# Epsilon and shift of a layer norm computed on GpSimd and not on DVE, in the recurrence layer of a four-layer kernel

### What is the reference?

```python
x = x + linear_attention(_layernorm(x), ...)
x = x + ffn(_layernorm(x), ...)
x = x + mamba(_layernorm(x), ...)      # the recurrence
x = x + ffn(_layernorm(x), ...)

def _layernorm(x, axis=-1, eps=1e-05):
    m = jnp.mean(x, axis=axis, keepdims=True)
    v = jnp.var(x, axis=axis, keepdims=True)
    return (x - m) / jnp.sqrt(v + eps)

# mamba: D_INNER 256, D_STATE 16
    xz = x @ W_in
    xc, z = jnp.split(xz, 2, axis=-1)
    xc = silu(depthwise_causal_conv(xc, conv_w, 4 taps) + conv_b)
    B_ssm = (xc @ W_xproj)[..., D_STATE:]
    delta = softplus(xc @ W_dt + b_dt)
    deltaA = exp(delta[..., None] * A)
    dx = delta * xc
    # for each position t:
        s = deltaA_t * s + dx_t[:, :, None] * B_t[:, None, :]
        y = einsum('bdn,bn->bd', s, B_t) + Dp * x_t
    return (y * silu(z)) @ W_out
```

### What does the change do?

In the recurrence layer the three helpers `vector_var` and `vector_shift` (on DVE) and `gpsimd_inverse` (on GpSimd) are replaced by `gpsimd_rstd`, which the class `Front` had already and which another layer uses. It computes var + epsilon, -mean, the power -0.5 and the shift (-mean * rstd) on GpSimd, one after the other. DVE keeps the statistics. The call stands where `gpsimd_inverse` stood, at pass 5.

```diff
--- before.py
+++ after.py
@@ -148,26 +148,6 @@
         pool.wait_ge(self.rstd_ready, u + 1)
         nc.gpsimd.tensor_tensor(self.shift[:], self.neg_mean[:], self.rstd[:],
                                 ALU.mult).then_inc(self.shift_ready, 1)
-
-    def vector_var(self, dve, u):
-
-        dve.wait_ge(self.mean_ready, u + 1)
-        after(dve, self.rstd_ready, u)
-        self.nc.vector.tensor_scalar_add(self.var_eps[:], self.mean_var[:, :, 1], LN_EPS).then_inc(self.eps_ready, 1)
-
-    def gpsimd_inverse(self, pool, u):
-
-        pool.wait_ge(self.eps_ready, u + 1)
-        after(pool, self.xn_ready, u)
-        after(pool, self.shift_ready, u)
-        self.nc.gpsimd.tensor_tensor(self.rstd[:], self.var_eps[:], self.consts["neg_half"][:],
-                                     ALU.pow).then_inc(self.rstd_ready, 1)
-
-    def vector_shift(self, dve, u):
-
-        dve.wait_ge(self.rstd_ready, u + 1)
-        self.nc.vector.scalar_tensor_tensor(self.shift[:], self.mean_var[:, :, 0], -1.0, self.rstd[:], ALU.mult,
-                                            ALU.mult).then_inc(self.shift_ready, 1)
 
     def scalar_normalise(self, act, u):
 
@@ -935,8 +915,8 @@
         def _(pool):
             nc.gpsimd.memset(b_diag[:, 0, 0, :], 0.0)
             nc.gpsimd.memset(xt[:, :, 0:TAPS - 1], 0.0).then_inc(zeros_ready, 1)
-            front.gpsimd_inverse(pool, 0)
-            front.gpsimd_inverse(pool, 1)
+            front.gpsimd_rstd(pool, 0)
+            front.gpsimd_rstd(pool, 1)
 
             def take_dx(u):
 
@@ -969,7 +949,7 @@
                         elif u + 1 < NU:
                             drive(u + 1, d - NI)
                     if k == 5 and u + 2 < NU:
-                        front.gpsimd_inverse(pool, u + 2)
+                        front.gpsimd_rstd(pool, u + 2)
                     if k == 11 and u + 1 < NU:
                         take_dx(u + 1)
                     if k in READS:
@@ -978,10 +958,7 @@
         @block.vector
         def _(dve):
             front.vector_stats(dve, 0)
-            front.vector_var(dve, 0)
-            front.vector_shift(dve, 0)
             front.vector_stats(dve, 1)
-            front.vector_var(dve, 1)
             weights.await_on(dve)
             nc.vector.memset(decay[:, :, :, 0:1], 0.0).then_inc(decay_zeroed, 1)
             for h in range(DI):
@@ -989,7 +966,6 @@
             for t in range(TAPS):
                 op = nc.vector.tensor_tensor(w_tap[:, t, :], w_in[:, 0:DI * P], conv_w[:, t, :], ALU.mult)
             op.then_inc(w_tap_ready, 1)
-            front.vector_shift(dve, 1)
 
             def drive(u, k):
                 h, j = divmod(k, NJ)
@@ -1033,10 +1009,6 @@
                     scan(u, k)
                     if k == 3 and u + 2 < NU:
                         front.vector_stats(dve, u + 2)
-                    if k == 4 and u + 2 < NU:
-                        front.vector_var(dve, u + 2)
-                    if k == 7 and u + 2 < NU:
-                        front.vector_shift(dve, u + 2)
             take_y(NU - 1, 1)
 
         @block.tensor
```

### What did one profiled run look like?

How to read it: one execution, slowest core, us unless ns; L and a number is a source line. 1 busy time by engine, 2 the same in 40 slices (tenths; PEclk the granted TensorE clock), 3 DMA queues, 4 the chain that set the end, 5 groups by cost and what they waited for, 6 DMA issues and landing times. The chain is left out here.

```text
span 1246.5 us, 21180 instructions
## 1 busy us (share of the span) xinstructions
PE 1049.5 (84%) x6848; PEld 716.2 (57%) x6848; DVE 1122.5 (90%) x1659; ACT 903.2 (72%) x1637; POOL 1036.8 (83%) x724
## 2 busy tenths in 40 slices
PE   5998999959688888988889888888898888877598
PEld 3666666747544555655646556556465565555466
DVE  4999999979719999999999999999999999999688
ACT  3444444449558688897988888979888889786495
POOL 5888888859426978989989889899898898999696
PEclk9999999969889899999999999999999999997889
DMA  5000000000042232331432333314323333140002
GB/s 188 1 1 0 0 0 0 1 1 2 34 137 74 97 91 99 119 87 69 120 87 102 91 99 119 88 69 120 86 103 89 101 120 87 69 120 35 1 35 102
DMA packets 86076, 88.58 MB, mean 71 GB/s; under 512 B 69472, under 2 KB 70240, under 8 KB 77664
## 3 DMA queue, kind: packets, MB, share of 16 engines
q1 hardware_dynamic: 85984, 87.41, 22.2%
HBM read 81.63 MB, written 6.03 MB: 70 GB/s over the span
## 5 line engine op out<-in xcount | busy, mean ns | idle before, releaser
L1322 ACT ACTIVATE mamba_decay<-mamba_delta,mamba_a_neg 128x510 f32<-128x510 f32 x512 | 350.1, 692 | 77.9 <-DVE mamba_quads L1011 57.1
L1011 DVE TENSOR_TENSOR_SCAN mamba_states<-mamba_decay,mamba_states 128x512 f32<-128x512 f32 x320 | 368.5, 1201 | 22.8 <-ACT mamba_decay L1322 18.6
L958 POOL TENSOR_TENSOR mamba_states<-mamba_states,mamba_b_all 128x1024 f32<-128x1024 f32 x160 | 377.5, 2390 | 5.0 <-DVE mamba_states L1011 4.9
L952 POOL TENSOR_TENSOR mamba_quads<-mamba_dx,mamba_b_all 128x1024 f32<-128x1024 f32 x96 | 228.1, 2401 | 76.8 <-PE mamba_ps_st L1122 75.1
L1011 DVE TENSOR_TENSOR_SCAN mamba_quads<-mamba_decay,mamba_quads 128x512 f32<-128x512 f32 x192 | 223.9, 1208 | 3.6 <-ACT mamba_decay L1322 2.0
L999 DVE TENSOR_TENSOR mamba_states<-mamba_ps_dx,mamba_b_all 128x1024 f32<-128x1024 f32 x128 | 154.0, 1203 | 29.7 <-DMA mamba_b_all<-b_rows 29.7
L1048 PE MATMUL mamba_ps_y<-ident,mamba_states 128*128 128x128 f32 x1280 | 174.2, 282 | 7.3 <-POOL mamba_states L958 7.3
L1048 PEld LDWEIGHTS mamba_ps_y<-ident,mamba_states 128*128 128x128 f32 x1280 | 143.1, 143 | 46.4 <-issue 34.0
L1122 PE MATMUL mamba_ps_st<-ident,mamba_quads 128*128 128x128 f32 x768 | 120.6, 280 | 58.2 <-ACT mamba_lifted_st L1314 55.3
L645 PE MATMUL att_ps_sum<-att_kv,att_triangle 128*128 128x288 f32 x512 | 142.3, 410 | 18.0 <-POOL att_kv L515 17.2
L1122 PEld LDWEIGHTS mamba_ps_st<-ident,mamba_quads 128*128 128x128 f32 x768 | 87.3, 143 | 117.5 <-issue 64.9
(11 more groups left out here) (141 smaller groups left out, 1896.7 us busy)
## 6 DMA issues: line engine op xcount, KB each, us to landing
mamba_b_all<-b_rows SPq DMA_DIRECT2D x64, 1024.0 KB, 4.6
mamba_b_diag<-b_diagonals SPq DMA_DIRECT2D x32, 256.0 KB, 2.8
out_x<-x_res SPq DMA_DIRECT2D x16, 256.0 KB, 2.0
x_res<-in_x SPq DMA_DIRECT2D x1, 3584.0 KB, 13.7
b_diagonals<-mamba_b_diag SPq DMA_DIRECT2D x4, 256.0 KB, 2.5
x_res<-in_x SPq DMA_DIRECT2D x1, 512.0 KB, 3.9
conv_w<-in_conv_w SPq DMA_DIRECT2D x1, 512.0 KB, 4.0
b_rows<-mamba_b_t SPq DMA_DIRECT2D x16, 32.0 KB, 1.6
```

What stands on the lines that cost most here:

```text
L952: nc.gpsimd.tensor_tensor(pair(u, k), dx[:, u % 2, h, :].unsqueeze(1).broadcast_to([P, GS, UC]), b_rows(u, j), ALU.mult).then_inc(pool_dri ...
L958: nc.gpsimd.tensor_tensor(pair(u, k), pair(u, k), b_rows(u, j), ALU.mult).then_inc(read_out, 1)
L1011: nc.vector.tensor_tensor_scan(flat, decay[:, n % ND].rearrange("p s t -> p (s t)"), flat, 0.0, ALU.mult, ALU.add).then_inc(scanned, 1)
L1322: nc.scalar.activation(decay[:, n % ND, :, 1:SEQ], seqs(delta[:, u % 2, h, :])[:, :, 1:SEQ], ACT.Exp, scale=a_neg[:, h, GS * j + g:GS * j ...
```

### How long did it take before?

| | |
|---|---|
| time, median of 3 runs | 1251.25 us (1249.01 to 1253.31) |
| profiled execution, its own time | 1248.18 us |
| span of the profile | 1246.5 us |
| busy PE, share of the span | 1049.5 us, 84% |
| busy DVE | 1122.5 us, 90% |
| busy ACT (ScalarE) | 903.2 us, 72% |
| busy POOL (GpSimd) | 1036.8 us, 83% |
| granted TensorE clock, mean | 0.967 |

### Did it help?

Change in run time: -0.76%.

| | before | after |
|---|---|---|
| time, median of 5 runs each | 1250.77 us (1248.61 to 1253.31) | 1241.94 us (1238.21 to 1242.65) |
| ratio after / before | | 0.9924, 95% interval 0.9903 to 0.9945 |
| span of the profile | 1246.5 us | 1240.9 us |
| busy DVE | 1122.5 us | 1109.2 us |
| busy POOL | 1036.8 us | 1045.7 us |

The kernel became faster by 9.5 us by the ratio (0.0076 of 1250.77), with an interval of 6.9 to 12.1 us; the two medians lie 8.8 us apart. The second is the same kernel's busy time in the stretch from 700 to 800 us (columns: PE, PEld, DVE, ACT, POOL, granted clock, DMA share, GB/s).

The account below looks back on a forecast made before the run. The prediction took DVE, busy 97.0 of every 100 us, as the bound in the recurrence. It summed 13 x 0.96 - 0.6 = 11.9 us of gain, giving 1239.3 us, range 1235 to 1247.

Parts of the forecast that it names:

- the shift's 0.96 us leaves DVE: DVE, behind the idle stretch of each unit: the shift, mostly a wait for GpSimd's product, goes; nothing idle stands behind it.
- all of it would shorten the unit, 0.96 us: Recurrence units on DVE, 49.90 us each: removing the shift was counted in full as 0.96 us gained a unit.
- the offset is worth nothing: DVE, ahead of the 1.20 us idle stretch: the offset delays its successor by only 0.05 us, so nothing was counted.
- GpSimd has room for 0.6 us: GpSimd: three added instructions of 0.20 us a unit fit, with 4.57 us idle before and about 2.9 us left after.
- The rival: GpSimd 1.6 us later against DVE; DVE's idle stretch grows to 2.3 us, about 1253 us; slower given 0.04, within 0.3% 0.09.
- the first unit loses 0.6 us: First unit of the loop: another wait, 2.43 us for GpSimd, stands there, so a loss of 0.6 us was counted.
- The count: thirteen units: Recurrence loop: of fourteen units with these instructions, thirteen gain 0.96 us; prologue, last two units and other layers keep their time.

### Why the gain came, and why it was 9.5 us and not 11.9

The main cause is that the shift had made DVE wait for GpSimd, and no longer does. With the shift alone moved to GpSimd the kernel took 1240.59 us against 1250.82 (ratio 0.992), as much less as with the whole change (0.9924). The instruction works on 128x4 values; alone it takes 0.16 us. In the steady units before the change it took 1.03 us and started the next instruction 0.96 us later, because a GpSimd product of 2.4 us, begun 1.35 us earlier, was running. It ended with that product, at 749.03. Moved two passes later it took 1.35 us and ended with the product beside it again (757.22 and 757.19). With the offset alone moved to GpSimd, the product beside the shift came later and the shift took 1.32 us, ending with it (751.52 and 751.50); a unit went from 49.90 to 50.17 us and the kernel from 1250.4 to 1257.9 us, of which the units make 3.8. In these three kernels the price of the instruction is what is left of the neighbour's product.

The Trainium skill, "SBUF — State Buffer", section "Who interferes with whom", says that a DVE instruction with two inputs in SBUF contends with a GpSimd instruction that reads SBUF, and that whichever starts first holds the shared interface until it is done. The traces agree for the shift, which reads the mean and the inverse deviation from SBUF, by the ends above. DVE's scans and drives read one of their two operands from PSUM, and kept their 1.20 us beside the same products.

Step by step:

- **That the shift's 0.96 us leaves DVE, with nothing idle behind it: right.** In the kernel after, the drive that had followed the shift starts at 2.25 us behind the scan of pass 7 and not at 3.21.
- **That all of it would shorten the unit, 0.96 us: wrong in size, and the step that made the sum too large.** A unit went from 49.90 to 49.17 us, 0.73. Off DVE came 0.96 for the shift and 0.05 for the offset, 1.01 us. Back came 0.19 us of waiting ahead of the first gated product, 0.06 in the idle stretch ahead of the scan of pass 7 (1.20 to 1.26), 0.03 as the gated product holds DVE for 0.61 us and not 0.58, and 0.02 ahead of a scan: 0.30 us, which leaves 0.71 of the measured 0.73. Thirteen units of 0.73 us are 9.5 us, where thirteen of 0.96 less 0.6 gave 11.9.
- **Where the 0.19 us came from: PE, a limit that the prediction did not name.** The first gated product of a unit, in which DVE multiplies the output of one half of the channels by its gate, needs the last matmul of the lifted states. That matmul kept its place, 14.24 us behind the scan of pass 7, before and after, while DVE arrived earlier. The first two rows are PE and DVE before, in the unit whose scan of pass 7 starts at 745.75; the others PE and DVE after, with that scan at 692.75:

```profile
759.99 0.43 PE L1048 MATMUL mamba_ps_y<-mamba_lifted_st,mamba_b_diag 128*32 128x128 f32 x8
```

```profile
761.29 0.66 DVE L1020 TENSOR_TENSOR mamba_y_gated<-mamba_ps_y,mamba_z_gate 128x512 f32<-128x512 f32 x1
```

```profile
706.99 0.43 PE L1020 MATMUL mamba_ps_y<-mamba_lifted_st,mamba_b_diag 128*32 128x128 f32 x8
```

```profile
707.54 0.69 DVE L996 TENSOR_TENSOR mamba_y_gated<-mamba_ps_y,mamba_z_gate 128x512 f32<-128x512 f32 x1
```

  Before, the matmul ended at 760.42 and DVE came at 761.29, 0.87 us later. After, it ended at 707.42 and DVE started at 707.54, so 0.12 us pass from the one to the other in any case: the room was 0.87 - 0.12 = 0.75 us, less than the 0.96 us to be won. The prediction had looked for slack on GpSimd's side and not for this one. In a kernel that leaves out 1.02 us of matmuls on PE ahead of it (the addition of x to the layer's output), the gated product started at 14.61 us and not at 14.79. That alone brought the unit only to 49.11 us, as a wait for ScalarE's decay grew by 0.14 us. So even with PE out of the way about 0.79 us a unit was to be had, not 0.96.
- **That the offset is worth nothing: right for the kernel before, wrong as a property of the offset.** It cost 0.14 us because it fell into the stretch in which GpSimd stood idle:

```profile
L156 DVE TENSOR_SCALAR mamba_var_eps<-mamba_mean_var x16: 144/145/171, 334.1 to 1038.2; 128x4 f32<-128x4 f32 x16
```

  Its removal was absorbed by the idle stretch behind it, as forecast. But with the shift alone moved, DVE runs ahead of GpSimd, the offset meets a running product, takes 1.11 and 0.54 us in turns, and units take 49.79 and 49.18 us. The delay of the offset makes 0.34 us of the long units' 0.61; the rest are waits beside 3.4 us of lowered clock (granted 0.50), which every long unit holds and no short one, and what brings that about is open. With the offset moved as well, ten of twelve units take 49.17 or 49.18 us. In the profiles the effects of the two moves on a steady unit do not add: -0.41 us for the shift alone, +0.27 for the offset alone, and -0.73 for both (the mean of twelve units, from 49.90 to 590.37 / 12 = 49.20, is -0.70). That the offset's move adds to the shift's is shown by the units alone: the timed kernels, 1240.59 us with the shift alone and 1241.94 with both, do not show it.
- **That GpSimd has room for 0.6 us: right, but for another reason than the one given.** Its 4.57 us of idle time were read as room, and the product behind the small instructions was to be ready 2.9 us ahead of the scan that needs it; it ended 2.4 us ahead (746.21 and 748.65). Neither was the limit. The room was 0.34 us, on the path from its last readout product through PE's sum and ScalarE's SiLU to a decay. In all but two of the steady units the change left 0.13 to 0.16 us of it (measured from the end of PE's sum to the end of the table load that ScalarE has to finish anyway). Another 0.6 us of work on GpSimd cost 0.33 us a unit, though GpSimd still stood idle for about 3 us in each.
- **The rival, that late readouts reach PE, ScalarE and the decays, and eat the gain: wrong in size here, right in mechanism.** This chain set the unit when GpSimd got another 0.6 us of work. At the size of the change it cost little: in two of the twelve units PE's sum came 0.06 and 0.17 us too late, DVE waited 0.2 and 0.3 us for the decay of pass 4, and these units took 49.27 and 49.37 us.
- **That the first unit loses 0.6 us: not borne out.** From the first statistics to unit 1 the layer gained 0.61 us. How this divides between the start and unit 0 is not clear: in this pair the start took 1.96 us longer, and unit 0 gained 2.56 us. One profile of each kernel does not settle a term of this size: in the kernel with the shift two passes later on DVE, the same stretch took 101.1 us, against 102.25 before.
- **The count: thirteen units.** Twelve intervals gave 8.43 us, the last two units and the end 0.70, the start 0.61: 9.74 us.

### What carries over to other kernels?

An instruction that takes far longer in one place than in another at the same size (here 1.03 us and 0.16), and whose end falls together with the end of an instruction on the neighbouring engine, is likely to be a wait: look at the phase between the two engines before you move it, and look at the other small instructions of the two engines, as a move shifts the phase for all. Idle time is slack only if what comes behind it is late for nobody; follow the last product before the wait to who reads it, through the buffers that it frees. When an instruction goes from the bound engine, its yield is at most the room between that engine and what it next needs from another whose own chain does not move, here 0.75 us to PE against 0.96 us removed.

### What did the runs show of the hardware?

- A TENSOR_SCALAR of 128x4 on DVE, with one input, waits for GpSimd as well: 0.145 us beside an idle GpSimd, 1.11 and 0.54 us beside a product, each ending within 0.04 us of it. The Trainium skill, "SBUF — State Buffer", section "Who interferes with whom", counts this operation among those that can enter a mode that uses both ports and then contend with GpSimd. The trace agrees by those three durations; it does not show the mode.
- The statistics (BATCH_NORM_STATS2, 276 ns each before and 275 after) did not wait for GpSimd, though its products ran beside them.
- With 1.02 us of matmuls a unit left out of the kernel before, five of twelve units had a stretch of seven or eight microseconds with a mean granted clock of 0.76 to 0.79, so part of it was at the lower level of 1.2 GHz, and each of these units was 1.5 us longer. In the other seven the clock stayed at 1.00. With the shift alone moved to GpSimd, every second unit held 3.4 us at a granted clock of 0.50 and was 0.61 us longer, a part of which is the offset's. The kernels before and after kept 1.00 from 500 to 1000 us. Why the clock fell is open.
